# Two image rows through a second DMA queue, and the first stencil product of TensorE ahead of its other operands

**Profiler page.** The page is one execution under the profiler, slowest core; times in us unless marked ns, Lnnn a source line. Parts: engine busy times, 40 slices in busy tenths (PEclk is TensorE's granted clock), DMA queues, the critical chain, the costliest instruction groups (busy, mean ns, idle before and its releaser), DMA issues.

```text
span 176.0 us, 1974 instructions; the slowest of 8 cores (173.2 to 176.0 us)
## 1 busy us (share of the span) xinstructions
PE 146.4 (83%) x642; PEld 102.1 (58%) x642; DVE 141.4 (80%) x294; ACT 108.0 (61%) x196; POOL 6.1 (3%) x10
## 2 busy tenths in 40 slices
PE   0079999999999996999639789996689999978980
PEld 0045555556564563564427569975557888866770
DVE  0389899999999999999998987579458628989672
ACT  2300799498977888986942954464527335892570
POOL 0000000000000000000001200000000000071001
PEclk9999999999999999999956999999975999999997
DMA  5898992000000000000000000000000000000004
GB/s 118 223 292 170 313 323 62 0 6 0 0 0 2 0 0 0 0 4 0 0 2 0 0 0 4 0 0 0 0 6 0 2 0 0 0 0 0 4 0 120
DMA packets 4062, 7.25 MB, mean 41 GB/s; under 512 B 850, under 2 KB 2516, under 8 KB 4052
## 3 DMA queue, kind: packets, MB, share of 16 engines
q1 hardware_dynamic: 3748, 6.80, 14.0%
q10 hardware_dynamic: 304, 0.33, 0.5%
HBM read 6.60 MB, written 0.53 MB: 41 GB/s over the span
## 4 chain that ended last, share of the span: by engine, by line
PE 54%; DVE 20%; issue 12%; DMA 5%; ACT 4%; POOL 1%; SPq 0%; POOLq 0%; DVEq 0%
PE psum L1357 20%; PE psum L1372 11%; DVE arena L425 6%; PE psum L1427 5%; PE psum L1638 5%; DMA img<-x 5%; DVE arena L422 3%; PE psum L1608 2%; PE psum L1515 2%; DVE red L568 2%; PE psum L1591 1%; DVE red L574 1%; PE psum L1535 1%; DVE small L422 1%; PE psum L1555 1%
## 5 line engine op out<-in xcount | busy, mean ns | idle before, releaser
L422 DVE TENSOR_TENSOR arena<-arena 128x768 f32<-128x768 f32 (+2 forms) x33 | 25.6, 800 | 0.7 <-ACT arena L1015 0.6
L1357 PE MATMUL psum<-img,cst 128*128 128x512 f32 (+1 forms) x32 | 13.1, 534 | 10.0 <-DMA img<-x 10.0
L1372 PE MATMUL psum<-arena,nident 128*128 128x512 f32 (+1 forms) x48 | 18.4, 498 | 1.2 <-DVE arena L425 1.2
L425 DVE SCALAR_TENSOR_TENSOR arena<-arena 128x768 f32<-128x768 int16 (+8 forms) x25 | 19.1, 795 | 0.3 <-ACT arena L1028 0.3
L1357 PEld LDWEIGHTS psum<-img,cst 128*128 128x128 f32 x32 | 6.4, 206 | 14.8 <-issue 14.4
L1427 PE MATMUL psum<-cst 128*128 128x256 f32 x52 | 14.3, 426 | 0.0
L425 DVE SCALAR_TENSOR_TENSOR arena<-img 128x768 f32<-128x768 f32 x8 | 7.6, 955 | 8.3 <-DMA img<-x 8.0
L1638 PE MATMUL psum<-arena,w1q 128*128 128x257 f32 x64 | 14.1, 380 | 0.0
L1638 PEld LDWEIGHTS psum<-arena,w1q 128*128 128x128 f32 x64 | 12.0, 189 | 2.1 <-issue 0.3
L425 DVE SCALAR_TENSOR_TENSOR arena<-psum,cw,arena 128x512 f32<-128x512 f32 x13 | 9.8, 750 | 4.0 <-ACT arena L1180 3.1
L1372 PEld LDWEIGHTS psum<-arena,nident 128*128 128x128 f32 x48 | 8.2, 189 | 8.0 <-issue 4.3
(11 more groups left out here) (231 smaller groups left out, 335.1 us busy)
## 6 DMA issues: line engine op xcount, KB each, us to landing
stage<-w SPq DMA_DIRECT2D x2, 1024.0 KB, 18.2
img<-x SPq DMA_DIRECT2D x4, 387.0 KB, 7.6
img<-x SPq DMA_DIRECT2D x1, 774.0 KB, 11.2
win<-w_in SPq DMA_DIRECT2D x1, 768.0 KB, 19.8
cst<-const SPq DMA_DIRECT2D x1, 715.5 KB, 13.4
wout<-w_out SPq DMA_DIRECT2D x1, 256.0 KB, 12.0
out<-out SPq DMA_DIRECT2D x2, 128.0 KB
out<-out ACTq DMA_DIRECT2D x2, 128.0 KB
```

Source lines behind the costliest of these rows:

```text
L422: return v.tensor_tensor(o, a, b, op)
L425: return v.scalar_tensor_tensor(out=o, in0=a, scalar=s, in1=b, op0=op0, op1=op1)
L1357: ins = mm(dst, weight[:, :], src[:, a:b, :], start=start, stop=stop)
L1372: ins = mm(dst, weight[:, :], src[:, first - a:last - a, :], start=start, stop=stop, skip_group_check=more)
```

**Timings so far.**

| what | value |
|---|---|
| time, median of 3 runs | 177.42 us (176.44 to 178.11) |
| profiled execution | 177.75 us |
| its span on the slowest core | 176.0 us |
| spans of the 8 cores | 173.2 to 176.0 us |
| TensorE busy | 146.4 us, 83% |
| VectorE busy | 141.4 us, 80% |
| ScalarE busy | 108.0 us, 61% |
| image rows by DMA | 387 KB a row, 774 KB the tail |
| identity by DMA | 64 KB |

**Reference program.**

```python
def tok(x):                                   # x: (16, 3, 256, 256)
    Ix = dwconv(x, [[-1,0,1],[-2,0,2],[-1,0,1]])
    Iy = dwconv(x, [[1,2,1],[0,0,0],[-1,-2,-1]])
    return jnp.sum(jnp.hypot(Ix, Iy), axis=1)  # (16, 256, 256)

h = tok(x)
h = concatenate([cls_tok, h], axis=1)          # 257 tokens
h = h + attention(layernorm(h))                # 27 queries by largest norm
h = h + ffn(layernorm(h))                      # bit_linear, conv1d, silu, bit_linear
```

**Modification.** Rows 1 and 3 are issued by ScalarE instead of SyncE: its queue then holds row 1, the identity, row 3, and SyncE's queue rows 0 and 2, the tail, and the rest. VectorE does the edge sum of row 2 after the two instructions that need rows 0 and 1. TensorE starts the gy of row 0 with the product of the row itself as soon as the identity and row 0 are there, runs six 128-column matmuls of the identity into a PSUM bank that is not yet in use, waits for the copies, row 2 and two edge sums, and then does the other three products. It waits for rows 1 and 3 only ahead of the next stencil.

```diff
         @block.sync
-            for r in (0, 2, 1, 3):
+            for r in (0, 2):
                 sp.dma_start(img[:, r:r + 1], x[:, r:r + 1]).then_inc(img_row[r], 16)

         @block.vector
             edge_row(0)
-            edge_row(2)
             back_taps(0)
             forward_taps(0)
+            edge_row(2)
             back_below(0)

         @block.scalar
+            act.dma_start(img[:, 1:2], x[:, 1:2]).then_inc(img_row[1], 16)
             act.dma_start(cst[:, C_IDENT:C_IDENT + P], const[:, C_IDENT:C_IDENT + P]).then_inc(ident_in, 16)
+            act.dma_start(img[:, 3:4], x[:, 3:4]).then_inc(img_row[3], 16)

         @block.tensor
+            def first_gy_stencil():
+                k = GY_REGION[0]
+                pe.wait_ge(ident_in, 16)
+                pe.wait_ge(img_row[0], IMG_IN)
+                add(k, ident, px(0, 2), start=True)
+                for _ in range(6):
+                    mm(A0[:, 0:P], ident, ident, start=True, stop=True)
+                pe.wait_ge(negated, 6)
+                pe.wait_ge(img_row[2], IMG_IN)
+                pe.wait_ge(edges_out, 2)
+                add(k, nident, edge[2])
+                add(k, ident, edge[0])
+                add(k, nident, px(2, 2), stop=True).then_inc(stencil_psum, 1)

-            pe.wait_ge(negated, 6)
-            for r in (0, 2, 1):
-                pe.wait_ge(img_row[r], IMG_IN)
-            gy_stencil(0)
+            first_gy_stencil()
+            pe.wait_ge(img_row[1], IMG_IN)
             pe.wait_ge(img_row[3], IMG_IN)
             gy_stencil(1)
```

**Forecast.** TensorE's gapless chain behind row 0's gy was taken as the bound. Start 9.0 us plus about 8.6 put the stencil's end at 17.6, 0.4 us later, giving 177.8 us, range 176.2 to 179.4.

**Outcome.** Change in run time: +1.9%.

| | before | after |
|---|---|---|
| time, median of 4 runs each | 177.54 us (176.44 to 178.11) | 180.43 us (179.94 to 180.81) |
| ratio, 95% interval | | 1.0191 (1.0154 to 1.0229) |
| profiled execution | 177.75 us | 180.35 us |
| span of the slowest core | 176.0 us | 178.6 us |
| spans of the 8 cores | 173.2 to 176.0 us | 175.3 to 178.6 us |

The change costs 2.9 us by the medians. The ratio, 1.0191, is not the quotient of these two medians (1.016), but that lies inside its interval. Means over all runs of a kernel, further down, leave out runs in the chip's slower state, one of ten for each of two kernels.

A forecast was written before the change was run, and what follows sets the result against it.

The forecast's parts named there:

- TensorE's chain has no gap behind the first stencil, so a delay there is passed on.: TensorE from 10.05 us: runs without a gap for 23.85 us, so the first stencil's gain or loss mostly passes on.
- The identity lands between 8.2 and 9.8 us, taken as 9.0, so the first product starts 1.05 us earlier than before.: Start of row 0's gy on TensorE: identity lands beside row 2, start taken as 9.0 us against 10.05; break-even 8.6.
- The stencil ends 8.6 us after its start, with 1.4 to 2 us for the added matmuls.: Row 0's gy on TensorE: first product 2.7 us, other three 4.2, six added matmuls at least 1.4, some 2 if slow.
- Nothing is lost on VectorE.: VectorE's early rows: row 1's taps ahead of row 2's edge cost nothing; that edge ends near 11.8 us.
- The effect ends with the delay.: Rest of the kernel: the change was said to act only in the first 20 us; no later effect was priced.
- The rival that the queues alone make the loss: Follow-up rival, early rows: identity and row 3 land late; without the six matmuls time stays 179.5 to 180.5 us; no chance given.

**Why the prediction was wrong.**

The prediction was 177.8 us, within 176.2 to 179.4, from a first stencil (gy of row 0) that is ready 0.4 us later; the time was 180.43, ratio 1.0191. The side was right and the size wrong.

**The main cause** is the six identity matmuls that the change puts between the first product and the other three. They stand on TensorE's path with no wait to fill, because the identity, which now comes behind row 1, lets the first product start no earlier than before (9.54 us in the mean over the cores against 9.34). With them taken out of the change the time falls from 180.43 to 178.27 us (ratio 1.0078 instead of 1.0191); put alone into the kernel before they cost 1.54%. They cost twice. First, the time from the start of the first product until ScalarE takes the stencil (the handover) grows from 7.80 to 9.02 us in the mean over the cores, and the pipeline behind it passes this on whole: the next stage takes 68.2 us in both. Second, more cores run into a stretch near 131 us in which TensorE's granted clock is 0.50, the 1.2 GHz level: 22% of the core spans (eight to a run) of the kernel before, 53% with the six matmuls, in the change or alone, and 66% with three of them put alone into the kernel before. It costs such a core 2.4 us, and another stretch near 121 us costs 1.6. In the profiled executions the mean core is 2.70 us longer, of which 1.41 are the handover and 1.19 these stretches.

Step by step; the second, the third and the last failed, the fourth in part:

- *TensorE's chain has no gap behind the first stencil, so a delay there is passed on.* Right: 2.53 us at the handover of the slowest core, 2.6 us in its span.
- *The identity lands between 8.2 and 9.8 us, taken as 9.0, so the first product starts 1.05 us earlier than before.* This gain did not come. On the slowest core the identity lands at 9.88 and the product starts at 9.93, 0.12 us earlier than on the slowest core before; over the eight cores it starts at 9.54 in the mean instead of 9.34, later by 0.20. Rows 0 and 1 were foreseen near 8, and VectorE starts on them at 7.33 and 8.20 on the slowest core without a wait between; it is the identity behind row 1 that came late, at 9.5 in the mean where it was there at 5.4 before. What is gained by not waiting for row 1 is given back by having the identity behind it. The Trainium skill, in "DMA: Bandwidth & Descriptors", section "Issuing engines are not separate DMA queues", says that transfers started from different engines share the same 16 DMA engines and interleave; the trace agrees, as with row 1 beside it row 0 reaches VectorE at 6.5 us in the mean over the cores and not at 5.2.
- *The stencil ends 8.6 us after its start, with 1.4 to 2 us for the added matmuls.* It was 9.82 on the slowest core and 9.02 in the mean. On the slowest core the handover missed the forecast of 17.6 by 2.15 us, of which 1.22 are here and 0.93 in the start. The matmuls took 2.56 us there (12.65 to 15.21), all at the slow rate of the first product, and the matmul behind them was slow as well. The forecast took a price of 0.117 us a matmul from a stage 100 us later, where TensorE was at full rate, and allowed for a few at the rate of the first product. Over the eight cores they took 1.5 to 2.6 us, by when each core sped up; part of the slow time would otherwise have fallen on the products behind them, so that taking them out shortened the stencil by 1.08 us in the mean. The sum also gave the other three products 4.2 us, where its own rows have 4.48 (12.74 to 17.22). And the trace of before held the spread already: 7.10 to 8.36 us over its eight cores, and the sum was made from the one core of 7.17.
- *Nothing is lost on VectorE.* It holds for the edge sum of row 2 (done at 10.89 on the slowest core, when TensorE wanted it at 15.21), but the forecast left out row 3, which moved too. VectorE waits for it until 13.7 in the mean, and had it without a wait before. The six matmuls hide that; with them removed, 0.78% stay: the stencil is handed over 0.33 us later than before in the mean, and the slowest core's chain runs through row 3's landing at 13.4.
- *The effect ends with the delay.* This was assumed without being said, and it failed: the time is that of the slowest of eight cores, and with six matmuls added in the first 20 us 53% of the core spans meet the half-rate stretch 110 us later, not 22%.

The rival that the queues alone make the loss falls as the main cause: put alone into the kernel before they cost 1.06%, and in the change with the matmuls taken out 0.78%. But they are what leaves the matmuls no wait. With all rows back on SyncE's queue, the identity alone on ScalarE's and all else of the change kept, the time is that of before (ratio 0.9999). There the identity lands some 4 us earlier, the matmuls fill a wait of TensorE and the stencil is handed over 1.18 us earlier, but 35% of the spans meet the half-rate stretch and the mean slowest core is as long as before.

What stays open: how the chip picks the moment at which it lowers the clock. Shown is that added matmuls raise the share of spans with the half-rate stretch near 131 us; in five of the seven profiled kernels the cores that have it are also sorted by the length of the first stencil, with the band moved by the matmuls that are added, and in the kernel with the old queues they are not. A kernel that fills TensorE's gaps ahead of 130 us was not tried, nor one with the old queues, the early product and no added matmuls.

**What to carry to other kernels.**

In these runs matmuls that were there only to keep TensorE busy delayed nothing where TensorE would have waited anyway (with the old queues), and cost time where it would not. So look for the releaser of the instruction behind them, and price them at the rate that TensorE has at that place (2.56 us for twelve records on the slowest core, where the forecast's full-rate price was 1.4). When a transfer is put ahead of another on one queue, list all who wait for the one behind: here the identity came some 4 us later. And where the slowest of several cores is the metric, read the step on every core: the spread of the first stencil's length over the cores before (7.1 to 8.4 us) was larger than the change that was forecast.

**What the runs showed of the hardware that was not expected.**

- TensorE's early slow phase has no fixed length. In the kernel before, the second product took 1.39 us on core 4 (11.36 to 12.75) and 2.56 us on core 1 (12.47 to 15.03), behind a first product of 2.69 us on both. The Trainium skill, in "TensorE: Matmul & The Clock Gate", section "What's actually happening", says that the default state is the throttled one, that activity releases the throttle, and that the transition point varies because the window in which the hardware watches that activity runs free and does not reset when a kernel starts; the trace agrees that the point varies, here from core to core of one execution.
- The granted clock column reads 1.00 from 9.9 us on (slowest core after the change), while the matmuls there take twice their later time (2.93 against 1.45 us for four). At the start of a kernel the durations, not the column, tell the rate.
- A difference in TensorE's first 10 us goes with a half-rate stretch of 2.4 us at 131 us. By the time from the first product to the handover of the first stencil, sixteen cores with six added matmuls (the changed kernel, and the kernel before plus six) have it exactly from 8.99 us on, and sixteen with none (the kernel before, and the same with only the queues changed) exactly up to 7.17. In the change without the six matmuls the edge lies higher: the cores of 7.41 and 7.49 have it.
